# Differential attention with routed experts: batch 0's attention sums are returned to SBUF during attention, and the experts' first weights load during routing

### What is the reference?

```python
h = _layernorm(x) * (1 + ca) + sa
q, k = (h @ Wq.T) * hd ** -0.5, h @ Wk.T            # 2H = 32 maps of hd = 8
attn_w = softmax(einsum('bhtd,bhsd->bhts', q, k))
aw = attn_w.reshape(B, H, 2, T, T)
aw = aw[:, :, 0] - lam * aw[:, :, 1]
attn = einsum('bhts,bhsd->bhtd', aw, v)             # v of width 16
attn = rms_normed(attn) * subln_w * (1.0 - LAMBDA_INIT)
x = x + ga * (attn @ Wo.T)
h = _layernorm(x) * (1 + cb) + sb
top_vals, top_idx = top_k(h @ router_w.T, 2); w = softmax(top_vals)
x = x + gb * sum_k(w_k * (square(relu(h @ w1[e_k])) @ w2[e_k]))
```

### What was edited?

- SyncE loads quad 3 (the fourth) not ahead of everything in attention's loop but inside the first pass, behind the placing of quad 1's first half.
- w1 (8 experts, 4 MB) is no longer loaded at the start of attention into `w1s`. Its space holds the sums of batch entry 0 first: SyncE loads them from `o_quads` in pass 9 of attention, and routing's transposes read them there.
- Routing no longer loads batch entry 0's sums; those of entry 1 are issued at once. w1 is loaded in routing when all eight tiles of entry 0 have been turned, ahead of w2.

```diff
--- before.py
+++ after.py
@@ -112,6 +112,7 @@
         expert_of = sb(top, "expert_of", [P, NTAB], I32)
         expert_f = sb(top, "expert_f", [P, NTAB])
         w1s = sb(top, "w1s", [P, NEXP, CE, HID])
+        o_first = [w1s[:, r * NEXP // 2:(r + 1) * NEXP // 2].rearrange("p n c h -> p (n c h)").rearrange("p (q t) -> p q t", q=QB) for r in range(2)]
         with ExitStack() as stacks:
             qs = [sb(stacks, f"a_q{r}", [P, 2, 2, BLK], BF16) for r in range(NBUF)]
             ks = [sb(stacks, f"a_k{r}", [P, 2, T], BF16) for r in range(NBUF)]
@@ -182,7 +183,7 @@
         eps, ops = ring[0:3], ring[3]
 
         c_in, s_zero, s_id, mod_in, lam_in, small_in = (sem(c, n) for n in ("c_in", "ident_zero", "ident_ready", "mod_in", "lam_in", "small_in"))
-        modT_in = sem(c, "modT_in")
+        modT_in, o_back = sem(c, "modT_in"), sem(c, "o_back")
         w_in = {n: sem(c, f"{n}_in") for n in names}
         x_in = [sem(c, f"p_x_in{n}") for n in range(2 * B)]
         w_turned, w_kept, e_ready, s_ready, modT_ps, modT_ready = (sem(c, n) for n in ("w_turned", "w_kept", "e_ready", "s_ready", "modT_ps", "modT_ready"))
@@ -323,11 +324,8 @@
                 if n == BLOCKS - 2:
                     place(0)
             place(1)
-            load_quad(NBUF - 1)
             for r in range(2):
                 sp.wait_ge(stored[r], STORES * B)
-            for n in range(NEXP):
-                sp.dma_start(g["w1s"][:, n], g["w1"][n].rearrange("(c p) h -> p c h", p=P)).then_inc(g["w_loaded"], 16)
             for q in range(QUADS):
                 if q:
                     store_o(q - 1)
@@ -337,11 +335,19 @@
                         load_quad(q + NBUF - 1)
                 if q + 1 < QUADS:
                     place(2 * q + 2)
+                if q == 0:
+                    load_quad(NBUF - 1)
+                if q == QB + 1:
+
+                    sp.wait_ge(ostored, 16 * q)
+                    for r in range(2):
+                        sp.dma_start(g["o_first"][r], g["od"].rearrange("(b q) p t -> b p q t", b=B)[0, :, :, r * BLK:(r + 1) * BLK]).then_inc(o_back, 16)
             store_o(QUADS - 1)
             sp.wait_ge(mod_ready, 1)
             sp.dma_start(g["modd"], mod[:]).then_inc(mod_out, 16)
             sp.wait_ge(ostored, 16 * QUADS)
             sp.wait_ge(mod_out, 16)
+            sp.wait_ge(o_back, 32)
             sp.wait_ge(small_in, 16 * CE)
 
         @block.gpsimd
@@ -834,13 +840,12 @@
                         load_o(it + 2, r)
 
             rows(0)
-            for r in range(2):
-                load_o(0, r)
             load_x(0)
             for r in range(2):
-                sp.wait_ge(S["turned"], TT * (1 + r))
                 load_o(1, r)
-
+            sp.wait_ge(S["turned"], 2 * TT)
+            for n in range(NEXP):
+                sp.dma_start(g["w1s"][:, n], g["w1"][n].rearrange("(c p) h -> p c h", p=P)).then_inc(g["w_loaded"], 16)
             for n in range(NEXP):
                 sp.dma_start(g["w2s"][:, n], g["w2"][n].rearrange("(c p) e -> p c e", p=P)).then_inc(g["w_loaded"], 16)
             for it in range(B - 1):
@@ -907,11 +912,13 @@
 
             def turn_o(it, r, tiles):
 
-                pe.wait_ge(o_in[r], 16 * it + 16)
+                if it:
+                    pe.wait_ge(o_in[r], 16 * it)
+                o = os_[r] if it else g["o_first"][r]
                 for t in tiles:
                     pe.wait_ge(turn_taken[t % 2], 4 * it + (2 * r + t // 2) + FREE)
                     for q in range(QB):
-                        last = pe.transpose(big[t % 2][:, q * P:(q + 1) * P], os_[r][:, q, t * P:(t + 1) * P], g["ident"][:])
+                        last = pe.transpose(big[t % 2][:, q * P:(q + 1) * P], o[:, q, t * P:(t + 1) * P], g["ident"][:])
                     last.then_inc(S["turned"], 1)
 
             def wo(it, r):
```

### What did one profiled run look like?

How to read it: one execution, slowest core, us unless ns; L and a number is a source line. 1 busy time by engine, 2 the same in 40 slices (tenths; PEclk the granted TensorE clock), 3 DMA queues, 4 the chain that set the end, 5 groups by cost and what they waited for, 6 DMA issues and landing times. The chain is left out here.

```text
span 1979.6 us, 41448 instructions
## 1 busy us (share of the span) xinstructions
PE 1731.9 (87%) x15392; PEld 739.3 (37%) x15393; DVE 1579.0 (80%) x2306; ACT 1404.2 (71%) x2685; POOL 366.1 (18%) x591
## 2 busy tenths in 40 slices
PE   7798999999999999999999999997566538999991
PEld 5341222222222222222222222221455437888881
DVE  6588999999999999999999999992788744444446
ACT  4457999999999999998999999996111214444440
POOL 6650101011011010110101101000033332222220
PEclk9898999999999999999999999999766659999995
DMA  7665122112112112122212221101744212222217
GB/s 211 190 182 153 44 45 45 44 42 47 45 39 51 41 38 54 35 44 49 41 45 42 48 45 37 31 17 62 260 149 148 75 65 71 63 64 63 64 56 259
DMA packets 106594, 153.48 MB, mean 78 GB/s; under 512 B 23343, under 2 KB 72628, under 8 KB 106424
## 3 DMA queue, kind: packets, MB, share of 16 engines
q1 hardware_dynamic: 95672, 130.12, 25.1%
q0 software_dynamic: 6528, 16.89, 2.4%
q10 hardware_dynamic: 4224, 4.19, 0.6%
HBM read 90.32 MB, written 61.08 MB: 76 GB/s over the span
## 5 line engine op out<-in xcount | busy, mean ns | idle before, releaser
L585 DVE TENSOR_REDUCE a_negmax<-a_mps 128x1 f32<-128x1024 f32 x1024 | 1175.1, 1216 | 97.4 <-PE a_mps L443 96.5
L733 ACT ACTIVATE a_p<-a_ring 128x512 f32<-128x512 f32 x2048 | 1104.9, 598 | 69.4 <-PE a_ring L465 54.4
L478 PE MATMUL a_ring<-a_p,a_v 128*32 128x256 f32 x8192 | 656.7, 392 | 18.9 <-ACT a_oT L698 18.9
L465 PE MATMUL a_ring<-a_q,a_k 51*128 51x512 bf16 x2048 | 637.8, 384 | 17.9 <-DMA a_q<-a_mparts 12.5
L443 PE MATMUL a_mps<-a_k,a_q 48*128 48x512 bf16 x2048 | 630.6, 384 | 12.5 <-DMA a_v<-v_quads 9.3
L478 PEld LDWEIGHTS a_ring<-a_p,a_v 128*32 128x32 f32 x8192 | 163.7, 108 | 428.2 <-issue 250.1
L465 PEld LDWEIGHTS a_ring<-a_q,a_k 51*128 51x128 bf16 x2048 | 127.5, 94 | 474.7 <-ACT a_p L733 400.2
L377 POOL TENSOR_TENSOR a_mparts<-a_mrow,a_unit 16x128 bf16<-16x128 f32 x64 | 28.6, 448 | 1072.6 <-ACT a_mrow L690 1072.6
L1347 DVE TENSOR_SCALAR e_relu<-e_hps 128x512 f32<-128x512 f32 x73 | 50.5, 692 | 143.8 <-PE e_hps L1279 143.8
L1279 PE MATMUL e_hps<-e_xT,e_w 128*128 128x128 f32 x1168 | 148.5, 281 | 14.3 <-issue 13.1
L1279 PEld LDWEIGHTS e_hps<-e_xT,e_w 128*128 128x128 f32 x1168 | 137.4, 193 | 37.0 <-issue 33.0
(11 more groups left out here) (189 smaller groups left out, 1210.5 us busy)
## 6 DMA issues: line engine op xcount, KB each, us to landing
o_quads<-a_oT SPq DMA_DIRECT2D x32, 512.0 KB, 2.6
m_o<-o_quads SPq DMA_DIRECT2D x8, 2048.0 KB, 10.1
a_k<-k_parts SPq DMA_DIRECT2D x384, 32.0 KB
a_q<-q_parts SPq DMA_DIRECT2D x384, 32.0 KB
e_x<-x_rows SPq DMA_DIRECT2D x76, 129.5 KB, 2.1
v_quads<-p_vaug SPq DMA_DIRECT2D x8, 1024.0 KB, 5.8
a_v<-v_quads SPq DMA_DIRECT2D x32, 256.0 KB
c_yk<-y_pairs SPq DMA_DIRECT2D x8, 1024.0 KB, 7.5
```

What stands on the lines that cost most here:

```text
L465: pe.matmul(eps[e % 3][:], ks[q % NBUF][rows, f // 2, u % ST * P:(u % ST + 1) * P], qs[q % NBUF][rows, u // ST, f // 2, :], start=True, st ...
L478: last = pe.matmul(ops[32 * f:32 * f + VW, cols], vs[q % NBUF][:, i, (f // 2) * VW:(f // 2 + 1) * VW], probs[u % NPROB][:, f, cols], start ...
L585: dve.tensor_reduce(negmax[m % NMAX][:, col:col + 1], mps[i % 2][:], AX.X, ALU.max, negate=True).then_inc(mtaken[i % 2], 1)
L733: act.activation(probs[w % NPROB][:, f, :], eps[e % 3][:], ACT.Exp).then_inc(edone, 1)
```

### How fast was the old version?

| | before |
|---|---|
| median of 3 runs | 1981.34 us (1979.98 to 1982.88) |
| profiled execution, its own time | 1981.37 us |
| its span | 1979.6 us |
| granted TensorE clock, mean | 0.938 |
| busy: PE, DVE, ACT, POOL | 1731.9, 1579.0, 1404.2, 366.1 us |
| DMA moved | 153.48 MB |

### What happened to the run time?

The edit saved 0.94% of the run time.

| | before | after |
|---|---|---|
| median | 1980.66 us (4 runs) | 1963.16 us (4 runs) |
| ratio | | 0.9906, 95% interval 0.9894 to 0.9918 |
| second series, medians | 1979.74 us (7 runs) | 1962.39 us (4 runs) |
| second series, ratio | | 0.9913, 95% interval 0.9897 to 0.9930 |
| span of the profiled execution | 1979.6 us | 1960.7 us |

The account below looks back on a forecast made before the run. The prediction saw everything stand still for transfers at two places, with VectorE's joins bounding what follows routing's start. Savings of 5.7 + 8.6 = 14.3 us off 1981.3 gave 1967.0 us, range 1962.5 to 1971.0.

Parts of the forecast that it names:

- the attention wait: Attention, 172 to 215 us: TensorE's 5.9 us wait for the third placing would go, 5.7 us saved.
- The cause of the late placing: Attention: the third placing, issued at 182.69, queued behind the loads of the fourth quad and w1, 4 MB from 177.45.
- The fourth quad's loads: Attention: sent behind the placing, they come some 10 us later, with first use still more than 10 us away.
- The start of routing: Between attention's last block and the first transpose: with sums already in SBUF, transposes start near 1379.5, 8.6 us saved.
- Nothing for the added transfers: 4 MB brought back during attention and w1's 4 MB ahead of w2 in routing: counted 0 for both.
- The way it could have ended slower: Returned 4 MB delay an attention placing 6 us; w1 with w2 delay routing's inputs 10 us or more: about 1983 us.

Follow-up runs that it names:

- second series: The changed kernel run once more, without edit, against the kernel before run once more: 1962.39 us against 1979.74 us, ratio 0.9913.

### Why was the prediction right in its places and 3 us short in the sum?

**Main cause of the outcome.** Two waits for transfers, in which TensorE, VectorE and ScalarE stood still, are gone. In attention one set of six small transfers that put row maxima into the score operand (a placing) came late. Attention's pace is marked by the last GpSimd operation on the maxima of each half quad (a split), 18.8 us apart when nothing stands still; the step between the two splits around the late placing went from 26.97 and 25.72 us (two traces of before) to 18.83 and 18.82 us: 6.9 to 8.1 us. At the start of routing, the time from attention's last store to the first transpose went from 13.9 to 5.25 us: 8.7 us. Together 15.6 to 16.8 us of the 17.5 us by which the median fell (1980.66 to 1963.16 us, ratio 0.9906, 95% interval 0.9894 to 0.9918). The changes were also run apart: with the fourth quad alone sent behind the placing the kernel took 1972.8 us, with w1's load alone moved into routing 1973.2 us, and with the return of the sums acting and the stall kept 1971.7 us, all against 1980.9 us.

**The step that missed: what a stall of TensorE costs.** The prediction took the attention wait at the 5.9 us that the waits name, less 0.2 for a normal placing, 5.7 us. It measured 8.1 us in the same trace (26.97 to 18.83 us), because the cost goes on behind the wait. Of the 6.5 us from 193.5 us on, before ran at a mean granted clock of 0.57, and the pairs of exponentials came 1.98 us apart instead of 1.10: ScalarE and VectorE waited for score products, which took 0.61 us each instead of 0.39. That it is the clock and no backlog was shown by giving TensorE 24 unused products during the wait: ScalarE and VectorE stood still for 5.4 and 5.1 us (6.2 and 6.1 before), the granted clock stayed 1.00, and the step fell from 26.97 to 23.93 us, 0.6 us of it by a shorter pause and 2.4 us by the clock. The step less its pause took 20.3 to 21.1 us in three traces with the wait unfilled, 18.6 us with it filled, and 18.6 us in the changed kernel, so the low clock cost 1.7 to 2.5 us. The timed runs with the unused products show no gain (ratio 0.9998, 0.9987 to 1.0009). The size of this term is what went wrong: 8.1 instead of 5.7 us in the first pair of traces, 7.4 us with only the return of the sums acting (26.20 us) and 6.9 us in the second pair. With 8.1 in its place the sum of 14.3 us is 16.7.

The granted clock has two levels here, 1.2 and 2.4 GHz (0.5 and 1.0 in the rows). The Trainium skill, "TensorE: Matmul & The Clock Gate", section "What's actually happening", says that a gate sets the array's clock by how busy the array has been recently. The trace agrees with that rule: the granted clock fell from 1.00 (175 to 187 us) to a mean of 0.57 (193.5 to 200 us) with the 5.9 us without work between them, and stayed at 1.00 when that wait was filled.

**The cause of the late placing: right in kind.** The prediction blamed the row of transfers ahead of it, w1 and the fourth quad together. Either of the two moved alone gave the undisturbed step (18.78 us with the fourth quad moved, 18.82 us with w1 moved). With w1 still ahead of the placing, but issued 14.7 us before it and not 5.2, the placing was on time, so it is the end of the row that counts, not its presence. The Trainium skill, "DMA: Bandwidth & Descriptors", section "Queues, rings and completion order", says that each DMA engine takes the descriptors of a row in ring order; the trace agrees with it, six transfers of 2 KB issued at 182.69 us were awaited until 193.57 us behind 4 MB issued from 177.45 us. For the forecast it means that the two moves, listed as separate parts of the change, buy the same microseconds once. The fourth quad's loads came 17.1 us later than before (from 185.09 instead of 167.96 us), where the prediction said some 10; no wait in the changed kernel's attention names them.

**The start of routing: right.** The forecast was that with the sums already in SBUF the first transpose waits for the triangle mask alone, 8.6 us earlier; measured were 8.7 us, in both traces of the change and in the kernel in which only the return acted. The mask had been named in advance: the transposes now wait for the mask (5.94 us from the last work before).

**Nothing for the added transfers: right.** The 4 MB of sums returned to SBUF during attention were issued at 524.58 us, 14.7 us ahead of the next placing at 539.29 us, and the step there is 18.80 us, an undisturbed one. w1 and w2 in one row in routing: from the first transpose to the experts' first product it took 248.5 and 248.2 us in the two traces of before, 249.7 and 247.7 us with the change, 248.5 us with w1's move alone. If there is a cost, it is smaller than the 2 us by which two traces of the change differ.

**What remains.** 0.7 to 1.9 us of the 17.5 are in neither term. It lies within what executions of one kernel differ by: the second split stood at 163.37 and 164.10 us in two traces of before, and the stretch from the first transpose to the experts differs by 2 us between two traces of the change. The difference of 18.9 us between the first pair of spans must not be shared out among causes: 3.2 us of it is a placing that was late in before (step from the 42nd to the 43rd split, 21.96 us) and as late in the change's second trace (22.34 us); what makes it late stays open.

**The way it could have ended slower** (the returned 4 MB hold up a placing by 6 us, w1 and w2 in one row hold up the next batch's inputs by 10 us or more) did not come: the step behind the return is undisturbed, and routing took as long as before within 2 us.

### What carries over to other kernels?

Price a stall of TensorE by the distance between two regular events on either side of it, against the same distance undisturbed, not by the wait's own figure; here a 5.9 us wait cost 8.1 us in one trace and 7.4 us in another. Before sizing several moves that clear the same queue, ask whether the first alone already ends the row of transfers in time: here either of two was enough. Data that the next stage needs at once can be brought back in the stage before, into space whose owner comes later; here it was issued right behind an urgent small transfer, 14.7 us ahead of the next, and held up nothing.

### What did the runs show of the hardware?

- A short wait is enough to bring the clock down: behind a pause of 1.8 us of TensorE that ended at 932.6 us, a window of before shows a granted clock of 0.50 from 933 to 935 us, and the step between two splits is 21.96 us instead of 18.8.

```profile
931.00:933.00 2.00, 0.37 (x4) 0.11 (x4) 0.71 (x1) 0.18 (x1) 0.00 (x0) 0.99 0.16 43
933.00:935.00 2.00, 2.00 (x16) 0.33 (x12) 1.23 (x1) 1.14 (x3) 0.00 (x0) 0.50 0.37 86
```

- How long the low level lasts differs between executions in the same place: from 155 to 160 us the mean granted clock was 0.69 in the first trace of before and 0.50 in the second, and the step from the first to the second split was 30.11 and 31.44 us, with the same kernel.
- With transposes alone on TensorE the granted clock rises to 1.00 as well (before, 0.50 from 1388 to 1392 us and 1.00 from 1396 to 1402 us):

```profile
1396.00:1402.00 6.00, 3.58 (x27) 2.63 (x25) 5.55 (x14) 0.00 (x0) 0.00 (x0) 1.00 0.94 346
```
